# Two attention stages: a PSUM bank of its own for the value accumulator, and a fifth probability chunk in the score bank

## What was changed

The value accumulator moves from bank 6 to bank 5 and the wait of unit 1 for `o_split` goes. Four of the five chunks of transposed probabilities stay in bank 4. The fifth is written to columns 312 to 439 of the second score bank of its own unit, which the scores leave free. ScalarE copies it first and by itself (128 columns, new semaphore `a_pt_last`), then the other four (512 columns). The second half of a unit's scores waits for `a_pt_last` of the unit two before, which used the same bank.

```diff
-                self.prob_t_ps = PSUM[:, 4:6, :].rearrange("p c (h n) -> p (c h) n", n=P)[:, 0:PC]
-                self.o_ps = PSUM[:, 6, 0:HPC * VW].rearrange("p (h n) -> p h n", n=VW)
+                self.prob_t_ps = PSUM[:, 4, :].rearrange("p (c n) -> p c n", n=P)
+                self.prob_t_last = [self.scores[:, z, 1, HPC // 2 * CTXP:HPC // 2 * CTXP + P] for z in two]
+                self.o_ps = PSUM[:, 5, 0:HPC * VW].rearrange("p (h n) -> p h n", n=VW)
                 self.o_t_bank = PSUM[:, 6, :]
@@ transposed (ScalarE)
-                act.activation(a.prob_t[j % 2][:], a.prob_t_ps, ACT.Copy).then_inc(a.pt_done, 1)
+                act.activation(a.prob_t[j % 2][:, PC - 1], a.prob_t_last[j % 2], ACT.Copy).then_inc(a.pt_last, 1)
+                act.activation(a.prob_t[j % 2][:, 0:PC - 1], a.prob_t_ps, ACT.Copy).then_inc(a.pt_done, 1)
@@ score (TensorE)
                 for c in range(2):
                     heads = slice(c * HPC // 2, (c + 1) * HPC // 2)
+                    if c == 1:
+                        after(pe, a.pt_last, u - 1)
@@ transpose_prob (TensorE)
-                    last = pe.transpose(a.prob_t_ps[:, c, :], a.pairs[j % 2][:, c, :], ident[:])
+                    ps = a.prob_t_ps[:, c, :] if c < PC - 1 else a.prob_t_last[j % 2]
+                    last = pe.transpose(ps, a.pairs[j % 2][:, c, :], ident[:])
@@ weigh_values (TensorE)
                 after(pe, a.o_done, u)
-                if j == 1:
-                    after(pe, a.o_split, b.count)
```

More of the change, by code:

```diff
@@ L256, in flamingo_kernel @@
             pt_done = sem("a_pt_done")
+            pt_last = sem("a_pt_last")
             pv_ps = sem("a_pv_ps")
```

## The computation

```python
x = x + tanh(g_xattn[0]) * _L0_xattn_ref(_layernorm(x), ctx, ctx, mask, ...)   # 16 heads of 16
x = x + tanh(g_ffn[0])   * _L0_ffn_ref(_layernorm(x), ...)                     # 8 experts, top 2, and a shared one
x = x + tanh(g_xattn[1]) * _L1_xattn_ref(_layernorm(x), ctx, padding_mask, ...)
x = x + tanh(g_ffn[1])   * _L1_ffn_ref(_layernorm(x), ...)
```

```python
scores = einsum('bhnd,bhmd->bhnm', Q, K) / sqrt(D)    # 256 x 77 for each head
attn = softmax(where(mask, -inf, scores))
out = einsum('bhnm,bhmd->bhnd', attn, V)
return out.transpose(0, 2, 1, 3).reshape(...) @ Wp + bp
```

## The kernel as it stood

| | |
|---|---|
| median of three runs | 1536.01 us |
| profiled execution: time, span | 1534.62 us, 1532.7 us |
| granted TensorE clock, mean | 0.923 |
| PE busy | 1328.1 us (87%) |
| DVE busy | 988.1 us (64%) |
| ACT busy | 564.3 us (37%) |
| POOL busy | 772.0 us (50%) |
| 60 to 345 us (first attention): PE, DVE, ACT busy | 273.45, 205.60, 107.60 us of 285 |
| 840 to 1110 us (second attention): PE, DVE, ACT busy | 243.49, 209.74, 96.67 us of 270 |

### Profiler output for the unedited kernel

The page is one execution under the profiler, slowest core; times in us unless marked ns, Lnnn a source line. Parts: engine busy times, 40 slices in busy tenths (PEclk is TensorE's granted clock), DMA queues, the critical chain, the costliest instruction groups (busy, mean ns, idle before and its releaser), DMA issues.

```text
span 1532.7 us, 28178 instructions
## 1 busy us (share of the span) xinstructions
PE 1328.1 (87%) x9188; PEld 1228.2 (80%) x9189; DVE 988.1 (64%) x2082; ACT 564.3 (37%) x1000; POOL 772.0 (50%) x925
## 2 busy tenths in 40 slices
PE   6999999977318999999669988898979999989998
PEld 5999999876208988888568888888867888878887
DVE  5777777688104533333367778787667867888886
ACT  2443444322003344444323333333334444534443
POOL 6555555255770011111287767677233545567776
PEclk9999999955558999999868999999979999999999
DMA  2223222221220032322211111111020000000001
GB/s 80 66 74 82 65 64 64 79 60 42 104 101 1 28 105 84 98 85 82 78 39 44 43 43 40 35 37 41 7 96 1 1 0 0 1 8 28 21 21 34
DMA packets 102218, 75.95 MB, mean 50 GB/s; under 512 B 49914, under 2 KB 92694, under 8 KB 101910
## 3 DMA queue, kind: packets, MB, share of 16 engines
q1 hardware_dynamic: 93408, 54.92, 12.8%
q0 software_dynamic: 6144, 16.79, 3.4%
q10 hardware_dynamic: 2614, 3.57, 0.7%
HBM read 40.90 MB, written 31.46 MB: 47 GB/s over the span
## 4 chain that ended last, share of the span: by engine, by line
PE 67%; DVE 14%; issue 11%; ACT 3%; POOL 2%; DMA 1%; DVEq 1%; ACTq 0%; POOLq 0%
PE PSUM L599 13%; PE PSUM L601 12%; PE PSUM L600 12%; PE PSUM L676 7%; PE PSUM L662 4%; DVE s_x L359 3%; PE PSUM L653 2%; PE PSUM L1341 1%; PE PSUM L1330 1%; PE PSUM L1420 1%; PE PSUM L2133 1%; PE PSUM L2115 1%; PE PSUM L2114 1%; DVE s_a_row_max L423 1%; PE PSUM L2125 1%
## 5 line engine op out<-in xcount | busy, mean ns | idle before, releaser
L676 PEld LDWEIGHTS PSUM<-s_a_v_diagonal,s_a_prob_t 128*128 128x128 f32 x1280 | 157.4, 192 | 39.2 <-issue 35.4
L676 PE MATMUL PSUM<-s_a_v_diagonal,s_a_prob_t 128*128 128x54 f32 (+2 forms) x1280 | 163.1, 276 | 28.2 <-DVE s_a_o_lo L446 18.4
L563 ACT ACTIVATE s_a_prob_t<-PSUM 128x640 f32<-128x640 f32 x128 | 89.8, 701 | 234.9 <-PE PSUM L662 221.1
L1068 POOL TENSOR_TENSOR s_m_x_hi<-s_m_bias,s_ones 128x128 fp32r<-128x128 f32 x72 | 28.9, 402 | 259.0 <-PE PSUM L1439 183.5
L1584 POOL TENSOR_TENSOR s_f_h_lo<-s_f_h,s_f_h_hi 128x512 fp32r<-128x512 f32 x64 | 89.7, 1410 | 111.8 <-ACT s_f_h_hi L1551 111.8
L556 ACT ACTIVATE s_a_prob<-s_a_prob 128x624 f32<-128x624 f32 x128 | 92.2, 720 | 115.9 <-DVE s_a_prob L430 115.9
L1304 DVE TENSOR_TENSOR s_m_h<-PSUM,s_m_h 128x256 f32<-128x256 f32 x72 | 30.6, 425 | 137.9 <-ACT s_m_h L1112 137.9
L423 DVE TENSOR_REDUCE s_a_row_max<-PSUM 128x8 f32<-128x624 f32 x128 | 102.1, 797 | 7.2 <-PE PSUM L653 4.8
L430 DVE TENSOR_TENSOR s_a_prob<-PSUM,s_a_row_max 128x624 f32<-128x624 f32 x128 | 103.1, 805 | 5.5
L599 PE MATMUL PSUM<-s_a_kd_hi,s_a_q_hi 128*128 128x312 f32 x256 | 88.6, 346 | 10.3 <-POOL s_a_kd_lo L785 6.0
L662 PE MATMUL PSUM<-s_ident,s_a_prob 128*128 128x128 f32 x640 | 96.2, 282 | 0.0
(11 more groups left out here) (299 smaller groups left out, 4595.0 us busy)
## 6 DMA issues: line engine op xcount, KB each, us to landing
s_m_xn<-sorted_x SPq DMA_DIRECT2D x12, 768.0 KB, 4.8
sorted_y<-s_m_xn SPq DMA_DIRECT2D x12, 768.0 KB, 3.7
sorted_x<-s_zeros SPq DMA_DIRECT2D x16, 512.0 KB, 3.3
s_x<-x SPq DMA_DIRECT2D x16, 256.0 KB, 3.2
s_moe_raw<-moe_w SPq DMA_DIRECT2D x16, 256.0 KB
y<-s_x SPq DMA_DIRECT2D x16, 256.0 KB, 2.1
s_late_raw<-moe_w SPq DMA_DIRECT2D x11, 256.0 KB, 2.7
s_a_ctx<-ctx SPq DMA_DIRECT2D x32, 78.0 KB
```

The source lines that it names most:

```text
L563: act.activation(a.prob_t[j % 2][:], a.prob_t_ps, ACT.Copy).then_inc(a.pt_done, 1)
L676: last = pe.matmul(a.o_ps[:, first:first + heads, :], a.prob_t[j % 2][:, c, :], a.v_diagonal[b.z][:, j // BT, at:at + heads * VW].rearrang ...
```

## Expected

At the removed second-stage wait VectorE's unbroken run, not TensorE, was taken as the limit. About 0.35 us for each of 30 blocks, 10.5 us, less 2 us gain, made 8.5 us: 1544.5 us, range 1535 to 1555.

## Measured

Change in run time: +0.46%.

The changed kernel takes 1542.3 us (median of 15 runs, 1538.55 to 1546.75); the kernel before took 1535.81 us (median of 15, 1530.1 to 1542.6). The ratio is 1.0046, with a 95% interval of 1.0029 to 1.0062: slower by 6.5 us by the medians, which is clear of the noise and under half a per cent.

What follows compares the result with a forecast made beforehand.

Steps and rivals of the forecast that it cites:

- The removed wait is worth 0 to 3 us: Unit 1's value products, second attention stage: dropping the output-residue wait only lengthens the projection's query-residue wait; gain perhaps 0 to 3 us.
- About 0.2 to 0.25 us at the next block's first scores, perhaps 0.1 at two other units: Both stages: second half of scores waits for the last chunk's copy, some 0.2 to 0.25 us per block; others 0.1 each.
- The same 0.35 us in each second-stage block: Second attention stage: its blocks counted among the 30 that lose about 0.35 us each, 10.5 us over both stages.
- a VectorE run later by 0.15 us: Second stage: ScalarE's extra copy time delays the rounded input and so VectorE's whole chain to the projection, 0.15 us per block.
- The sign: Whole kernel: predicted slower, chance 0.68, against same 0.20 and faster 0.12.

## Looking back

### Why the kernel became slower, and which steps of the prediction held

**The main cause.** The second half of each unit's scores now waits for ScalarE to have copied the fifth chunk of the unit two before, and in three of four units that copy ends just after TensorE could have gone on. In the first attention stage, where TensorE is the limit, a block takes 18.009 us instead of 17.755. With the residue wait removed and the copy split in two, but the chunk in a bank that no score touches, so that nothing waits between the halves, a block took 17.807 us: 0.20 of the 0.25 us come with the wait between the halves, 0.06 with the second copy, and -0.01 with the removed wait (17.745 when it was removed alone). Copying the small chunk last, which makes it later and adds no work, took 19.638 us a block and 1579.45 us in all. A wait at the same place that was satisfied long before gave 17.752. So in the blocks it is the lateness of the chunk, not the wait instruction, and only to a quarter ScalarE's second copy. These blocks are a third of what the profiles lose (3.2 of 9.5 us); most of the rest is lost at the starts of the two stages, taken up below. In the whole time the shares are less certain: against 1534.63 us for the kernel before in the same series, the removed wait alone gave 1532.72, the second copy with it 1537.72, and the wait between the halves as well (the changed kernel with the old wait back) 1541.19.

**"The removed wait is worth 0 to 3 us": right.** TensorE had waited for the output residue and, 1.9 us of work later, for the query residue, both from one unbroken run of VectorE. With the first wait gone, the second grew from 4.2 to 20.6 us between 840 and 1110 us. Alone, the removal gave 1532.72 us, ratio 0.9994 (0.9977 to 1.0012); put back into the changed kernel, the wait gave 1541.19 us against the changed kernel's 1542.3 and 1544.38. In the first stage the value products of unit 1 start 0.24 us earlier after ScalarE's rounding of the transposed outputs, and the projection starts 3.33 us after it, before and after the change.

**"About 0.2 to 0.25 us at the next block's first scores, perhaps 0.1 at two other units": right in kind, shared out otherwise.** The times that follow are counted from ScalarE's rounding of the transposed outputs, which comes once in each block. At the first of these places the weight load did stand 0.19 us for the fifth chunk, and the value products behind the scores began 0.17 us later (6.22 us before, 6.39 after). But they then took 1.22 us instead of 1.32, with ScalarE's copies no longer late for them, and the next transposes begin at 7.38 before and 7.45 after. With two copies and no wait between the halves they begin at 7.44, so here the wait itself costs next to nothing. One unit later the products behind the scores begin at 9.10 and 9.32, which is 0.15 us more lost; by the transposed outputs at 17.19 and 17.46 another 0.05 is lost. Sum 0.27 in that block, where 0.35 was forecast. The prediction counted the wait and not what it took the place of. The products behind a late wait also run less tightly: 0.25 us from the first to the next instead of 0.15. The Trainium skill says, in "TensorE: Matmul & The Clock Gate", section "Step-by-step: what each phase is for", that the engine pulls a weight load ahead of running products; the rows agree as far as they go, since in the changed kernel weights that waited for the fifth chunk until 224.58 are followed by their product at 224.59, where the weights of the first product of the other half were loaded at 223.80 for a product at 223.92.

**"The same 0.35 us in each second-stage block": wrong.** From the first of ScalarE's roundings to the last the second stage took 291.0 us before; it took 289.3 and 290.2 in two profiles of the changed kernel and 290.7 with the old wait put back into it. Part of that is a shorter first block after a late start (18.8 us in the first two, 20.0 in the third, 21.2 before); without it the same stretch is 270.5, 271.4 and 270.7 us against 269.8 before and 269.3 to 272.2 in the other kernels without the new wait. Where 0.35 us a block would be 5 us, no loss is clear of this spread. TensorE's losses there can end in its wait for VectorE's run to the query residue, which grew from 4.2 to 20.6 us; that this run alone sets the pace is not shown, since VectorE also waited 27.1 us for TensorE's key products between 840 and 1110 us. The prediction's other term there, a VectorE run later by 0.15 us, came to 0.1 at most: VectorE waited for the rounded input 13.2 us in 12 blocks before and 15.5 in 13 after.

**What the prediction lacked: the starts of the two stages.** In the first block of the first stage the fifth chunk is 1.45 us late in all three profiles with the new wait and the small copy first (two of the changed kernel, one with the old wait back). Counted from the third unit's first copy by ScalarE, which starts at 38.71 us before and at 41.08 in the changed kernel, the first rounding came 12.4 to 12.5 us later in the four kernels without the new wait and 15.5 to 15.7 us later in these three: 3.2 us more. The granted clock from 36 to 48 us was 0.72 in the three and 1.00 in the four; 0.28 of 12 us is 3.4 us, by this estimate the whole of it. At the start of the second stage the chunk is again 1.45 us late in the two profiles of the changed kernel, but 0.88 us with the old wait back. From the last hidden tile of the mixture of experts to the first rounding it took 75.1 and 75.3 us in those two, 70.9 in the third, and 69.6 to 70.3 in the four without the new wait. Here too the clock goes with the time: over 16 us it was 0.52 in the two, 0.79 in the third and 0.82 to 0.84 in the four, and 0.32 of 16 us is 5.1 us (an estimate), where 5.2 were lost. So by these estimates the starts are slow for the most part because TensorE's clock was at its lower level for longer. What brings that is not shown. It went with the new wait in the first start, three profiles against none of four, but with the small copy last the clock did not fall there in spite of a stand of 1.94 us, and the first rounding still came 14.3 us after the third unit's first copy.

**The sum.** Forecast 8.5 us, measured 6.5. The sign, the wait between the halves as a cost, and the worth of the removed wait held. That the size came out near is partly luck, because two errors met: no clear loss in the blocks of the second stage (5 us too much), and no price for the starts (too little). By the profiles the three kernels with the new wait and the small copy first have a mean span of 1542.2 us (1545.2, 1539.0, 1542.3) against 1532.7 for the four without it (1532.7, 1529.2, 1531.2, 1537.5): 9.5 us, of which 3.9 are the first start (0.7 of it scatter from before the wait acts), 3.2 thirteen blocks of the first stage and 3.8 the second start; the rest gives 1.4 back. The medians of the timed runs lie 6.5, 6.6 and 9.7 us above those of the kernel before. They also put the two copies without a wait between the halves at 1.0021 (1.0005 to 1.0037), more than the 1 us a stage that their blocks show; that share of the total is not settled.

The PSUM page of the Trainium skill ("PSUM — Partial Sum Buffer", section "PSUM bank collisions raise a hardware error") holds that two engines may not use one bank and quadrant at once, whatever columns they touch. By that rule the second half of the scores must wait for the copy of a chunk that lies beside it, though no byte is shared. No run here shows a collision.

### What to carry to other kernels

Where an engine stands at two waits in a row for the same producer, taking the first away can merely lengthen the second, as here; look at when the producer's unbroken run ends. Moving a buffer into free columns of another's bank ties the two schedules together: before doing it, compare the end of the reader with the start of the next writer of that bank, unit by unit, and look at the first block by itself, where the engines are not yet in step. When a new wait is priced, subtract what the same engine already waited a little later. Read the granted clock of the stretch as well before a delay is put down to the wait.

### What the runs showed that was not expected

- Four waits more in each block that were satisfied in time cost nothing there (17.752 us against 17.755), while one that is late also loosens the products behind it: the first takes 0.41 us instead of 0.31 and the next begins 0.25 us after it instead of 0.15. Nearly the same shows without any wait for a chunk where the weights load only 0.03 us ahead of their product (0.39 and 0.23 us, in the kernel before too).
- With a chunk that was expected about 0.45 us later, a block lost 1.63 us, more than three units times 0.45: the three late units lost 0.45 to 0.50 us each, and the fourth, in time until then, 0.13.
- A stand of TensorE of 1.45 us in the first block was followed by some 7 us at the lower clock level, 1.2 instead of 2.4 GHz, in three profiles; stands of 1.38 to 1.44 us in nearly the same place in the four kernels without the new wait, and one of 1.94 us with the small copy last, were not.
- The starts of the two stages, two stretches of 12 and 16 us, cost more in the profiles of the changed kernel than the 0.25 us in each steady block of the first stage: about 8 us against 3.2.
